# Loops written out on every engine, and the second feed-forward layer of a batch made within the attention of the following batch

## The diff under test

The `Fori` loops of all engines become Python loops, so every batch is its own stretch of instructions and waits compare with constants. The second feed-forward layer of batch b - 1 is made in the slots of the attention of batch b (`FIN`, `finish`), in the buffers of `make`; `x_all` has a block of zeros in front, for the call within batch 0. Only the last batch's layer comes after the attention. The stores of batches 0 to 5 are issued within the last batch.

```diff
+FIN = {28: ["c_xt"], 36: ["c_r"], 38: ["c_k"], 43: ["c_v"]}
...
-        x_all = sb("x_all", [128, B * T])
+        x_all = sb("x_all", [128, (B + 1) * T])
...
-            with pe.Fori(0, B - 1) as b:
+            for b in range(B - 1):
                 for g in range(G):
                     now = loop_now(b, g)
                     slots(now, range(CUT, NS))
...
+            def finish(now, name):
+                c = now.fin
+                if name == "c_xt":
+                    pe.wait_ge(F["xn"], c + 1)
+                    turned(now, name, m_xn)
+                elif name == "c_r":
+                    pe.wait_ge(F["mix"], 2 * c + 1)
+                    by_tiles(now, name, m_xr, wr_s[:])
+                elif name == "c_k":
+                    pe.wait_ge(F["mix"], 2 * c + 2)
+                    features(now, name, wk_s[:], m_xk[:])
+                elif name == "c_v":
+                    pe.wait_ge(F["ka"], c + 1)
+                    by_tiles(now, name, m_kr, wv_s[:])
...
-            with pe.Fori(0, B // 2) as i:
-                ffn(pair_of(i))
+            for name in FIN_UNITS:
+                finish(END, name)
...
+            def finish(now, s):                    # ScalarE
+                c = now.fin
+                if s == 28:
+                    take(now, "c_xt", m_xt[:, 1:T + 1], F["xt"])
+                if s == 30:
+                    act.wait_ge(F["xt"], c + 1)
+                    act.activation(m_xr[:], m_xt[:, 0:T], ACT.Copy, scale=om[:, 0:1]).then_inc(F["prev"], 1)
+                    act.activation(m_xk[:], m_xt[:, 0:T], ACT.Copy, scale=om[:, 1:2]).then_inc(F["prev"], 1)
+                if s == 36:
+                    act.wait_ge(*unit_done(now, "c_r"))
...
+                    act.activation(m_sig[:], bank_of(now, "c_r")[:], ACT.Tanh, scale=0.5).then_inc(F["sig"], 1)
+                if s == 38:
+                    act.wait_ge(*unit_done(now, "c_k"))
+                    act.activation(m_kr[:], bank_of(now, "c_k")[:], ACT.Relu).then_inc(F["kr"], 1)
+                    act.wait_ge(F["kr"], c + 1)
+                    act.activation(m_kr[:], m_kr[:], ACT.Square).then_inc(F["ka"], 1)
...
+                    if now.fin is not None and now.s0 + n == 20:      # GpSimd
+                        norm_last(now.fin)
...
+            def finish(now, s):                    # VectorE
+                c = now.fin
+                xb = x_all[:, c * T:(c + 1) * T]
+                if s == 19:
+                    dve.wait_ge(s_x2, 1 + G * c)
+                    moments(c, xb, m_xin, m_stats, m_mv, m_var, S0)
+                    variance(c, m_stats, m_mv, m_var, S0)
+                if s == 25:
+                    normalise(c, m_xin, m_xn, m_mv, m_rstd, S0)
+                if s in (32, 33):
...
+                if s == 44:
+                    dve.wait_ge(F["sig"], c + 1)
+                    dve.wait_ge(*unit_done(now, "c_v"))
+                    dve.scalar_tensor_tensor(out=m_sig[:], in0=m_sig[:], scalar=1.0, in1=bank_of(now, "c_v")[:],
+                                             op0=ALU.add, op1=ALU.mult).then_inc(F["gated"], 1)
+                    dve.wait_ge(F["gated"], c + 1)
+                    dve.scalar_tensor_tensor(out=xb, in0=m_sig[:], scalar=0.25, in1=xb, op0=ALU.mult,
+                                             op1=ALU.add).then_inc(F["x"], 1)
```

More of the change, by code:

```diff
@@ L79 @@
 TOP_AT = (54, 55, 56, 58, 59, 62, 63, 64)
+FIN = {28: ["c_xt"], 36: ["c_r"], 38: ["c_k"], 43: ["c_v"]}
+FIN_UNITS = [u for s in sorted(FIN) for u in FIN[s]]
 BATCH_UNITS = [u for s in sorted(MADE) for u in MADE[s]]
@@ L89, in _sequence @@
     for it in range(ITERS + 1):
[L90 to L95, removed]
+        for n in range(NS if it < ITERS else CUT):
+            for name, d in REGULAR.get(n, []):
+                if 0 <= it + d < ITERS:
+                    seq.append((name, it + d))
             s = it * NS + n - CUT
@@ L99, in _sequence @@
                     seq.append((name, s // (G * NS) + 1))
-    return seq
+            if 0 <= s < B * G * NS and it < ITERS:
+                for name in FIN.get(s % (G * NS) + CUT, []):
+                    seq.append((name, s // (G * NS)))
+    return seq + [(u, B) for u in FIN_UNITS]
 SEQ = _sequence()
@@ L108 @@
 class Now:
-    it: object
-    its: int
+    it: int
     g: int
-    batch: object = None
+    batch: int
     made: object = None
-    mades: int = -1
     s0: int = 0
+    fin: object = None
     first: bool = False
@@ L151, in macaron_kernel @@
         heads = sb("heads", [128, 4 * HG * T + 10 * T])
-        arenas = {"even": probs_t, "odd": heads, "heads": heads}
+        arenas = {"heads": heads}
         used = {stage: 0 for stage in arenas}
@@ L159, in shared @@
             return arena[0:rows, used[stage] - width:used[stage]]
-        def twice(rows, width):
-            return [shared(rows, width, "even"), shared(rows, width, "odd")]
-        x_all = sb("x_all", [128, B * T])
+        x_all = sb("x_all", [128, (B + 1) * T])
         ident = sb("ident", [128, 128])
@@ L183, in macaron_kernel @@
         table = sb("table", [128, 1])
[L186 to L190, removed]
         m_xin, m_xn, m_xk, m_xr, m_kr, m_sig, m_xn2, m_xt2 = (
@@ L242, in macaron_kernel @@
             sem(n) for n in ("s_const", "s_late", "s_x0", "s_xin", "s_cvt", "s_masks", "s_power", "s_wlz"))
-        F = {n: sem(f"s_c_{n}") for n in ("xin", "stat", "mv", "mean", "var", "rstd", "xn", "xtp", "xt", "prev", "mix",
-                                          "r", "k", "kr", "ka", "v", "sig", "gated", "x")}
+        F = {n: sem(f"s_f_{n}") for n in ("xin", "stat", "mv", "mean", "var", "rstd", "xn", "xt", "prev", "mix", "kr",
+                                          "ka", "sig", "gated", "x")}
         M = {n: sem(f"s_m_{n}") for n in ("xin", "stat", "mv", "mean", "var", "rstd", "xn", "xt", "prev", "mix", "kr",
@@ L249, in macaron_kernel @@
                                           "rank", "code", "codel", "onehot", "selb")}
+        s_xz = sem("s_xz")
         s_zero, s_gb, s_ident, s_ffn, s_scaled = (sem(n) for n in ("s_zero", "s_gb", "s_ident", "s_ffn", "s_scaled"))
@@ L278, in macaron_kernel @@
                    "lat1": (M["latc"], 2, 2), "imp": (M["row"], 1, 1), "codes": (M["codel"], 1, 1),
+                   "c_xt": (F["xt"], 1, 1), "c_k": (F["kr"], 1, 1), "c_r": (F["sig"], 1, 1), "c_v": (F["gated"], 1, 1),
                    "tr_q": (M["nq"], 1, 1), "tr_k": (M["ck"], 1, 1), "gather": (M["selb"], 1, 1)}
@@ L283, in number @@
             if name in BATCH_UNITS:
-                return now.made, now.mades
-            return now.it + d, now.its + d
+                return now.made
+            if name in FIN_UNITS:
+                return now.fin
+            return now.it + d
         def bank_of(now, name, d=0):
-            return x_bank[PLACE[name, number(now, name, d)[1]] % 2]
+            return x_bank[PLACE[name, number(now, name, d)] % 2]
         def unit_done(now, name, d=0):
-            return s_unit[name], number(now, name, d)[0] + 1
+            return s_unit[name], number(now, name, d) + 1
         x_view = x.rearrange("b (n p) c -> p b n c", p=128)
@@ L303, in macaron_kernel @@
         N_LATE = 16 * len(late)
[L304 to L308, removed]
         def loop_now(b, g):
-            return Now(G * b + g, g, g, b, b + 1, 1, NS * g)
+            return Now(G * b + g, g, b, b + 1, NS * g, b)
         def last_now(g):
             it = ITERS - G + g
-            return Now(it, it, g, B - 1, last=it == ITERS - 1)
+            return Now(it, g, B - 1, None, NS * g, B - 1, last=it == ITERS - 1)
         def after(now):
[L320 to L325, removed]
+            it = now.it + 1
+            return Now(it, it % G, it // G, now.made, now.s0 + NS, now.fin, last=it == ITERS - 1)
+        END = Now(ITERS, 0, B, fin=B)
+        NOW0 = Now(0, 0, 0, first=True)
+        MADE0 = Now(-1, G - 1, -1, 0)
         @block.sync
@@ L329, in load_x @@
             def load_x(b, done):
-                sp.dma_start(x_all[:, b * T:(b + 1) * T].rearrange("p (n c) -> p n c", n=NT),
+                sp.dma_start(x_all[:, (b + 1) * T:(b + 2) * T].rearrange("p (n c) -> p n c", n=NT),
                              x_view[:, b]).then_inc(done, 16)
@@ L417, in _ @@
             load_wcs(1)
-            for b in range(2, B):
-                load_x(b, s_xin)
             def mid(now):
@@ L455, in _ @@
             head(NOW0)
-            with sp.Fori(0, B - 1) as b:
+            for b in range(2, B):
+                load_x(b, s_xin)
+            for b in range(B - 1):
                 for g in range(G):
@@ L459, in _, with store @@
                     head(after(loop_now(b, g)))
+            def store(b):
+                sp.wait_ge(F["x"], b + 2)
+                sp.dma_start(out_view[:, b], x_all[:, (b + 1) * T:(b + 2) * T].rearrange(
+                    "p (n c) -> p n c", n=NT)).then_inc(s_store, 16)
             for g in range(G - 1):
                 mid(last_now(g))
```

(124 more changed lines are left out.)

## What the kernel has to compute

```python
def ffn(x):                                    # x: (8, 512, 128)
    xr = mu_r * x + (1 - mu_r) * x_prev
    xk = mu_k * x + (1 - mu_k) * x_prev
    r = sigmoid(xr @ W_r.T)
    return r * (square(relu(xk @ W_k.T)) @ W_v.T)

x = x + 0.5 * ffn(layernorm(x))
x = x + attention(layernorm(x))    # 16 heads; low-rank, 32 chosen and window keys, mixed by a gate
x = x + 0.5 * ffn(layernorm(x))
```

## Baseline

| what | value |
|---|---|
| median of 3 runs | 1659.06 us (1657.01 to 1659.58) |
| the profiled execution's own time | 1659.59 us |
| span of its profile | 1657.8 us |
| granted clock of TensorE, mean | 0.98 |
| busy: TensorE, GpSimd, VectorE, ScalarE | 95%, 80%, 74%, 58% |
| chain that ended last: TensorE, VectorE, issue | 85%, 8%, 3% |

### One profiled run, no edit

How to read it: one execution, slowest core, us unless ns; L and a number is a source line. 1 busy time by engine, 2 the same in 40 slices (tenths; PEclk the granted TensorE clock), 3 DMA queues, 4 the chain that set the end, 5 groups by cost and what they waited for, 6 DMA issues and landing times.

```text
span 1657.8 us, 34439 instructions
## 1 busy us (share of the span) xinstructions
PE 1579.9 (95%) x10016; PEld 1035.3 (62%) x10016; DVE 1233.1 (74%) x3425; ACT 965.3 (58%) x2922; POOL 1328.3 (80%) x1255
## 2 busy tenths in 40 slices
PE   4899999999999999999999999999999999999965
PEld 2566666666666666666666666666666666666644
DVE  4568877778777886688777787777866887677668
ACT  2366555656655665665556566556656655666634
POOL 1588888889878888888878898888888888888841
PEclk9799999999999999999999999999999999999988
DMA  2421231222222122212322222221222123222101
GB/s 70 123 53 48 57 93 51 59 59 60 78 53 65 49 75 72 59 50 54 94 50 59 59 58 79 54 65 51 73 75 56 50 53 94 59 57 62 39 1 51
DMA packets 96993, 102.27 MB, mean 62 GB/s; under 512 B 37408, under 2 KB 55072, under 8 KB 96800
## 3 DMA queue, kind: packets, MB, share of 16 engines
q1 hardware_dynamic: 95248, 98.93, 22.7%
q10 hardware_dynamic: 1552, 0.95, 0.2%
HBM read 27.95 MB, written 2.10 MB: 18 GB/s over the span
## 4 chain that ended last, share of the span: by engine, by line
PE 85%; DVE 8%; issue 3%; SPq 1%; ACT 1%; POOL 1%; DMA 0%; DVEq 0%; POOLq 0%; ACTq 0%
PE bank L591 31%; PE bank L612 15%; PE bank L513 11%; PE bank L623 9%; PE bank L509 6%; PE bank L596 2%; PE bank L503 2%; PE bank L707 2%; PE bank L634 2%; PE bank L645 1%; DVE negmax L1261 1%; SPq L369 1%; PE bank L539 1%; PE bank L599 1%; PE bank L647 1%
## 5 line engine op out<-in xcount | busy, mean ns | idle before, releaser
L997 POOL TENSOR_SCALAR probs<-probs,linv 128x256 f32<-128x256 f32 (+3 forms) x1024 | 1113.3, 1099 | 222.9 <-DVE linv L1284 218.3
L808 ACT ACTIVATE probs<-bank,negmax 128x256 f32<-128x256 f32 (+3 forms) x1024 | 533.7, 526 | 519.3 <-DVE negmax L1261 408.6
L591 PE MATMUL bank<-heads 96*128 96x128 f32 (+3 forms) x2048 | 671.6, 440 | 3.6 <-DMA heads<-heads 2.9
L1261 DVE TENSOR_REDUCE negmax<-bank 128x1 f32<-128x128 f32 (+2 forms) x768 | 367.1, 505 | 194.1 <-PE bank L599 103.7
L591 PEld LDWEIGHTS bank<-heads 96*128 96x128 f32 x2048 | 320.5, 192 | 162.6 <-issue 136.8
L612 PEld LDWEIGHTS bank<-ident,probs 128*128 128x128 f32 x2560 | 290.5, 141 | 164.0 <-issue 129.4
L612 PE MATMUL bank<-ident,probs 128*128 128x128 f32 x2560 | 386.8, 274 | 3.8 <-DVE probs_t L1275 1.4
L808 ACT ACTIVATION_READ_ACCUMULATOR probs<-bank,negmax 128x1 f32 x1024 | 203.6, 199 | 0.0
L1275 DVE COPY probs_t<-bank 128x512 f32<-128x512 f32 (+2 forms) x384 | 179.6, 495 | 1.7 <-PE bank L612 1.7
L823 ACT ACTIVATE probs_t<-bank 128x128 f32<-128x128 f32 (+2 forms) x384 | 159.4, 453 | 13.8 <-issue 8.1
L1256 DVE TENSOR_REDUCE negmax<-bank 128x2 f32<-128x512 f32 x128 | 87.9, 687 | 49.2 <-PE bank L596 45.6
(11 more groups left out here) (206 smaller groups left out, 1858.3 us busy)
## 6 DMA issues: line engine op xcount, KB each, us to landing
heads<-heads SPq DMA_DIRECT2D x768, 64.0 KB, 2.0
wcs_s<-in_wc SPq DMA_DIRECT2D x32, 256.0 KB, 3.2
wcw_s<-in_wc SPq DMA_DIRECT2D x32, 256.0 KB, 3.2
heads<-k_out SPq DMA_DIRECT2D x128, 64.0 KB, 2.0
ksh<-s_out SPq DMA_DIRECT2D x384, 4.0 KB, 1.7
wq_s<-in_wq SPq DMA_DIRECT2D x32, 144.0 KB, 2.4
heads<-m_ck SPq DMA_DIRECT2D x32, 128.0 KB, 2.0
x_all<-in_x SPq DMA_DIRECT2D x8, 256.0 KB, 4.5
```

The costliest lines, as they stand in the source:

```text
L591: pe.matmul(o[:, at:at + w], qh[:, h * T + qt * 128:h * T + w], (k1h, kwh)[a][:, h * T:h * T + w], start=(at == 0), stop=False)
L808: m = act.activation(probs[:, p + at:p + at + w], s_bank[S_BANK[n]][:, at:at + w], ACT.Exp, bias=negmax[:, r:r + 1], accum_out=lsum[:, i:i ...
L997: m = pool.tensor_scalar(cols, cols, linv[:, i + j:i + j + 1], None, ALU.mult)
L1261: m = dve.tensor_reduce(negmax[:, r:r + 1], src[:, at:at + w], axis=AX.X, op=ALU.max, negate=True)
```

## Forecast, written ahead of the run

The prediction took TensorE to bound the attention, so work added there is paid nearly in full and work removed from the end is won in full. Sum: 1659 - 40 - 13 + 26 + 2 = 1634 us, between 1619 and 1650.

## Timing with the edit

Faster: a run takes 1.5% less time than it did.

| | before | changed |
|---|---|---|
| median time | 1659.32 us (1657.01 to 1659.85, 4 runs) | 1634.36 us (1633.06 to 1636.40, 4 runs) |
| ratio | | 0.9853, 95% interval 0.9836 to 0.9870 |
| span of the profile | 1657.8 us | 1631.3 us |

The kernel became 25 us faster. These lines of the page of the changed kernel answer to the earlier trace rows: TensorE's busy time and instructions, its 40 slices, and the group of query products, whose last two fields are the idle time just before it and what ended it.

What follows compares the result with a forecast made beforehand.

Steps and rivals of the forecast that it cites:

- The end of the kernel: Feed-forward stage after attention, 60.4 us: with one lone batch left there (17 us, store 3 us), about 40 us saved.
- The loop turns: First product of the attention loop body: TensorE's stops for "issue", 1.9 us each, vanish in straight code, saving about 13 us.
- The layers within attention: Eight calls inside attention add 26 us of TensorE products, plus 2 us for VectorE and ScalarE work and PSUM banks.
- The way to the slower side: In attention, VectorE and ScalarE work delays slots 2.5 us a call; written-out code stops like turns: 1665 us, chance 0.08.

## Review

### Why the prediction was right, and where it missed

The changed kernel was predicted at 1634 us and took 1634.36. Two things made it faster. Writing the loops out gave some 14 us: alone it brought the ratio to 0.9914. The move of the second feed-forward layer gave the other 10 us or so (from 0.9914 to 0.9853): it won 42.0 us at the end of the kernel and paid 30.6 us of them back inside the attention. By the intervals of the ratios either share can be 4 or 5 us off.

By the traces the parts are: the end of the kernel -42.0 us, the loop turns -14.9 us (1473.1 before against 1458.2 without loops and without layers within attention), the layers within attention +30.6 us, the start -0.2 us; together -26.5 us, which is the difference of the spans. Each of the three predicted terms was off by 2 to 3 us and the errors nearly cancel, so the agreement to 0.4 us is luck; the changed kernel's own executions lay between 1633.06 and 1636.40 us.

- **The end of the kernel: -40 us predicted, -42.0 measured.** Seven of the eight second feed-forward layers left a stage in which TensorE waited on a chain of other engines: it was busy for 33.5 of the 61 us there. Behind the last attention update the kernel took 61.2 us with four pairs of batches and 19.2 us with one batch. The lone batch took 15.7 us and its store 2.7 us, where 17 and 3 were estimated.
- **The loop turns: -13 us predicted, -14.9 measured (14.3 with the loops alone written out, 14.9 us in the medians).** The size held, the mechanism did not. The prediction took TensorE's own stop for "issue" (1.9 us at a turn) as the cost, and counted seven of them. There are six, since a loop of seven passes turns back six times, 11.2 us in all; and TensorE is not the only engine that stops. With TensorE's loop alone written out the ratio was 0.9981, with ScalarE's too 0.9987, and only with VectorE's too 0.9915. TensorE's idle time between the first and the last attention update says the same: 19.2 us before, 21.0, 20.3 and 8.6 us in these three. Taking its own stop away only put a wait for another engine in its place. No kernel had VectorE's loop alone written out, so how much its stop costs by itself is not shown. TensorE's stop also cost it the clock, which the prediction left out: in four of the six turns its granted clock fell behind the stop. This is how the 7 us behind each turn of the kernel before look (the clock is the number before the last two):

```profile
276.50:283.50 7.00, 7.00 (x25) 4.31 (x26) 4.92 (x17) 2.80 (x8) 3.85 (x5) 0.76 0.13 32
470.25:477.25 7.00, 7.00 (x25) 4.77 (x26) 5.12 (x17) 3.02 (x9) 4.08 (x5) 0.76 0.12 29
663.95:670.95 7.00, 6.66 (x33) 4.20 (x34) 5.28 (x18) 3.28 (x10) 4.40 (x5) 1.00 0.13 30
856.65:863.65 7.00, 7.00 (x25) 4.42 (x26) 5.00 (x17) 2.85 (x8) 3.79 (x5) 0.76 0.12 28
1050.00:1057.00 7.00, 6.65 (x33) 4.19 (x34) 5.07 (x17) 3.42 (x11) 4.43 (x5) 1.00 0.14 34
1242.80:1249.80 7.00, 6.99 (x25) 4.14 (x26) 4.69 (x15) 2.61 (x8) 3.74 (x4) 0.76 0.14 32
```

  At 0.76 for 7 us, TensorE does the work of 5.3. The four falls make 6.7 us, and with the 11.2 us of stops 17.9 us. That fits the 17.2 us that went between the updates with TensorE's, ScalarE's and VectorE's loops written out. With all five written out it was 14.3 us; there the clock was 0.57 from 1568 to 1576 us, near the end of the attention, where in the kernel before it was 1.00, and that takes back 3.4 us. So the 13 us of the prediction came near by luck: one turn too many, and no clock. With TensorE's loop alone written out the clock was 1.00 behind all six turns, and the kernel gained next to nothing all the same: the waits for the other engines remained.
- **The layers within attention: +28 us predicted, +30.6 measured.** The products were put at 26 us and take 25.4 us from start to start in the changed kernel. What the calls cost beside them was put at 2 us and is 5.2 us, 0.65 us a call. TensorE's idle time between the updates accounts for 3.3 us of it (10.4 us against 7.1 us without the calls), most of it in eight waits of 0.2 us for VectorE ahead of a query product, 1.5 us that are not there without the calls, and in waits of 3.9 us in place of 2.7 for the bank that ScalarE empties in a slot. The other 2 us stand in no wait that the profile names, and no run took VectorE's and ScalarE's new work away by itself. With each product of the calls issued twice the attention grew by 20.8 us in the trace (23 us by the ratios), where the second issue takes 24.8 us, so part of the 5.2 us was likely time that TensorE could have used.
- **The way to the slower side** needed the written-out code to stop by itself as long as the turns did, and calls that hold up the passing on of the slots from engine to engine by 2.5 us each, beside their products. Neither came: with all loops written out TensorE's products had no wait for "issue" of such length left inside the attention, and the calls cost 0.65 us each beside their products.

The Trainium skill, in "Runtime: NRT & Kernel Launch", section "Instruction fetch mechanics", says that code is fetched ahead only in sequence, and that a taken branch to a target outside the two pages at hand stops the engine until the page is fetched. The traces agree in what can be seen, stops of 1.55 to 2.35 us at the backward turns of TensorE, ScalarE and VectorE and none of that length at the same places in straight code; that a fetch is what the engines wait for, no run here shows.

### What to carry to other kernels

Where one engine bounds a long stage and another stage at the end leaves that engine waiting on a chain, the second can be made inside the first, at the price of its work on the bounding engine and some waits: here 3.8 us a call, of which 3.2 were products, against some 6 us a layer at the end (42.0 us for seven). There are eight calls for these seven layers, as the one within the first batch makes a layer of zeros; a kernel without it was not tried.

A stop that several engines make at the same point can hide behind one another: with TensorE's loop written out, and then ScalarE's, almost nothing was gained, and with VectorE's too nearly all, since at each step the trace names only the wait that ends last. So look at every engine that hands work on in the relay before judging such a stop by the busiest one.

### What was not expected

- A turn of a loop stopped TensorE for 1.55 to 2.00 us in the kernel before, and ScalarE for 1.66 to 1.98 us and VectorE for 1.94 to 2.35 us in the kernel with TensorE's loop alone written out. It can cost TensorE its clock: over the 7 us behind stops of 1.85, 1.87, 1.99 and 2.00 us it was granted 0.76, a mix of its two levels of 1.2 and 2.4 GHz, and 1.00 behind the two others, of 1.55 and 1.91 us. Length alone does not tell which.
- The change also moved the loads of batches 2 to 7 behind the first loads of the heads. In the changed kernel VectorE, whose program waits for all of them before the loop's first slot, stood 4.3 us there, once (total us, times, longest):

```profile
DVE heads L1234 <- DMA x_all<-in_x: 4.3, 1, 4.3
```

  TensorE followed it:

```profile
PE bank L502 <- DVE heads L1235: 3.1, 1, 3.1
```

  Before, the heads' loads stood behind those of the batches instead, and TensorE waited 2.9 us for them, so the first update came at the same time (123.5 and 123.3 us). With the loops written out and the loads left in their old place it came at 119.0 us. Most of that difference goes with the clock: from 78 to 93 us it was 0.77 in the kernel before and in the changed one, which is 3.4 us of TensorE's work, and 1.00 with the loops written out, where TensorE's wait for the heads was 2.6 us. The loads' place was not tried by itself, so what part it has in this stays open.
